# A graph attention layer on one core: opening and passage written out, values of 8 tiles made in the layer stage, c loaded in three parts

## What was changed

1. Opening: x is loaded on SyncE's queue right behind w_nat, its first four tiles in two loads; a1, a2 and w_t are issued by ScalarE. The scale of the columns W·a comes from the norm of a, not from that of W·a, and the norm of W from w_nat.
2. Layer stage: the order of every step is written out for each engine. Normalising goes to ScalarE (even tiles) and GpSimd (odd ones), with VectorE doing tiles 0 and 2. Turned tiles use three banks. VectorE also makes both values of the first 8 tiles. The first half of the spread of s comes behind projection 7. GpSimd makes the constants.
3. Passage: the least of -0.8 d is found by a spread transpose and one reduce. The exponential of c reads PSUM with that as its bias, with no scratch row, and g and p_scale are one exponential. An exponential with no user comes ahead of the passage.
4. c: VectorE transposes c_col in blocks of 32 x 32, GpSimd stores them in four pieces, and SyncE loads c in three parts of 512 KB each, with eight edge tiles behind each but the last.
5. First change of group: the rows are copied behind one high part, not two.

The core of the diff (the orders written out are cut to pieces of them):

```diff
-    BUSY_START, BUSY_SPLIT, BUSY_C = 6, 8, 5
+    BUSY_START, BUSY_SUMS, BUSY_SPLIT, BUSY_FIRST = 5, 1, 1, 1
...
-    BY_VECTOR = [0, 2] + list(range(4, T, 4))
-    BY_SCALAR = [1] + sorted([*range(5, T, 4), *range(6, T, 4)])
-    BY_GPSIMD = list(range(3, T, 4))
+    X_CHUNKS = [(0, 2), (2, 4)] + [(a, a + XB) for a in range(XB, T, XB)]
+    BATCHES = [(a, a + 2) for a in range(0, 2 * XB, 2)] + [(a, a + XB) for a in range(2 * XB, T, XB)]
+    BATCH_OF = {t: m for m, (a, b) in enumerate(BATCHES) for t in range(a, b)}
+    BY_VECTOR = [0, 2]
+    BY_SCALAR = [1, 3] + list(range(4, T, 2))
+    BY_GPSIMD = list(range(5, T, 2))
+    EARLY_V = U
...
             sp.dma_start(w_nat[:], w_v).then_inc(w_nat_loaded, 16)
-            for n, a in enumerate((a1, a2)):
-                sp.dma_start(a_sb[:, :, n], a.rearrange("(c p) -> p c", p=P),
-                             allow_slow_non_contiguous=True).then_inc(w_nat_loaded, 16)
-            sp.dma_start(w_f[:, :, 0:F], w_tv).then_inc(w_t_loaded, 16)
-            for m in range(T // XB):
-                sp.dma_start(x_sb[:, m * XB:(m + 1) * XB, :], x_v[:, m * XB:(m + 1) * XB, :])\
-                  .then_inc(x_loaded[m], 16)
+            for m, (t0, t1) in enumerate(X_CHUNKS):
+                sp.dma_start(x_sb[:, t0:t1, :], x_v[:, t0:t1, :]).then_inc(x_loaded[m], 16)
...
-            sp.wait_ge(c_turned_kept, 1)
-            sp.dma_start(c_flat, c_turned[:]).then_inc(c_flat_stored, 16)
-            sp.wait_ge(c_flat_stored, 16)
-            sp.dma_start(c_row[:, WG:N], c_flat.rearrange("t p -> (t p)")[WG:N].partition_broadcast(P))\
-              .then_inc(c_row_loaded, 16)
-            with sp.Fori(1, Q) as q:
-                load_tiles(0, q, False)
+            def load_c(g):
+                sp.dma_start(c_row[:, g * WG:(g + 1) * WG],
+                             c_flat.rearrange("t p -> (t p)")[g * WG:(g + 1) * WG].partition_broadcast(P))\
+                  .then_inc(c_row_loaded, 16)
+
+            load_tiles(0, 1, False)
+            sp.wait_ge(c_flat_stored, 16 * (P // T))
+            for g in range(1, NG):
+                load_c(g)
+                if 1 + g < Q:
+                    load_tiles(0, 1 + g, False)
...
+                if t == BY_GPSIMD[0]:
+                    pool.wait_ge(w_hi_ready, 2)
+                    nc.gpsimd.tensor_copy(w1_hi[:], w_hi[:, :, F:F + 1].to_broadcast([P, KC, P])).then_inc(w1_ready, 1)
+                if t == BY_GPSIMD[1]:
+                    pool.wait_ge(w_lo_ready, 2)
+                    nc.gpsimd.tensor_copy(w1_lo[:], w_lo[:, :, F:F + 1].to_broadcast([P, KC, P])).then_inc(w1_ready, 1)
+                if t == BY_GPSIMD[2]:
...
+            pool.wait_ge(c_blocks_ready, 1)
+            for b in range(P // T):
+                pool.dma_start(c_flat[:, b * T:(b + 1) * T], c_blocks[b * T:(b + 1) * T, :]).then_inc(c_flat_stored, 16)
...
+            for n, a in enumerate((a1, a2)):
+                act.dma_start(a_rows[n * KC:(n + 1) * KC, :], a.rearrange("(c p) -> c p", p=P)).then_inc(a_loaded, 16)
+            act.dma_start(w_f[:, :, 0:F], w_tv).then_inc(w_t_loaded, 16)
...
+            act.wait_ge(w_nat_loaded, 16)
+            nc.scalar.activation(squares[:], w_nat[:], ACT.Square, accum_out=sumsq[:, 0:1]).then_inc(sumsq_ready, 1)
+            act.wait_ge(a_kept, 1)
+            nc.scalar.activation(squares_a[:], a_sb[:].rearrange("p n c -> p (n c)"), ACT.Square, accum_out=sumsq[:, 1:2])\
+                .then_inc(sumsq_ready, 1)
+            std_of(0)
+            act.wait_ge(sumsq_summed, 1)
+            act.wait_ge(norm_tiny_ready, 1)
+            nc.scalar.activation(norms[:], ps[:, bank_n, 0:2], ACT.Sqrt, bias=norm_tiny[:, 0:1], scale=W_UP ** -2)\
+                .then_inc(norms_ready, 1)
+            act.wait_ge(w_t_loaded, 16)
+            act.wait_ge(w_scale_ready, 1)
+            nc.scalar.activation(w_hi[:, :, 0:F], w_f[:, :, 0:F], ACT.Copy, scale=w_scale[:, 0:1]).then_inc(w_hi_ready, 1)
+            std_of(1)
+            act.wait_ge(wa_done, 1)
+            act.wait_ge(wa_scale_ready, 1)
+            nc.scalar.activation(w_hi[:, :, F:FW], wa_in_psum, ACT.Copy, scale=wa_scale[:, 0:1]).then_inc(w_hi_ready, 1)
+            normalise(1)
+            split_hn_hi(0)
+            split_hn_hi(1)
+            normalise(3)
+            std_of(2)
+            split_hn_hi(2)
+            keep_h(0)
...
+            nc.scalar.activation(table_ready[:], eps_sb[:], ACT.Exp)
...
-                act.wait_ge(t_row_ready, m + 1)
-                nc.scalar.activation(c_row[:, part], t_row[:, part], ACT.Exp, scale=exp_scale[:, 4:5])\
-                    .then_inc(c_exp_ready, 1)
...
+            def exp_c(m):
+                k0, k1 = FIRST_PARTS[m]
+                bank, column = bank_s + k0 // CT, k0 % CT * P
+                act.wait_ge(s_spread, k0 // CT + 1)
+                nc.scalar.activation(c_row[:, k0 * P:k1 * P], ps[:, bank, column:column + (k1 - k0) * P], ACT.Exp,
+                                     bias=exp_bias[:, 0:1], scale=exp_scale[:, 4:5]).then_inc(c_exp_ready, 1)
...
+            act.wait_ge(c_bias_ready, 1)
+            exp_c(0)
+            act.wait_ge(gp_args_ready, 1)
+            nc.scalar.activation(gp[:], gp_args[:], ACT.Exp).then_inc(gp_ready, 1)
+            exp_c(1)
+            exp_c(2)
+            act.wait_ge(gp_ready, 1)
+            for m in range(len(FIRST_PARTS)):
+                first_hi_part(m)
+            act.wait_ge(h_kept, T - 1)
+            act.wait_ge(last_but_one_kept, 1)
+            nc.scalar.activation(c_col[:], h_sb[:, :, F], ACT.Exp, bias=exp_bias[:, 0:1], scale=exp_scale[:, 0:1])\
+                .then_inc(c_col_ready, 1)
...
-                    if not (last and u == U - 1):
+                    if u == U - 1 and not last or not first and u < U - 1:
                         values_hi(q * U + (u + 1))
-                    if first and u == 0:
-                        split_first_parts()
-                    else:
+                    if not (first and u == 0):
                         split_hi(u, q * U + u, q * U)
             tiles_group0(0, True, False)
...
+            def tiles_later(g, ahead):
                 for u in range(U):
-                    if u == AHEAD:
+                    if u == ahead:
...
+            tiles_later(1, 1)
+            with act.Fori(2, NG) as g:
+                tiles_later(g, AHEAD)
...
+            def value_hi(t):
+                dve.wait_ge(h_kept, t + 1)
+                nc.vector.tensor_copy(v_sb[:, t, 0, 0:F], h_sb[:, t, 0:F]).then_inc(v_hi_early, 1)
+
+            def value_lo(t):
+                dve.wait_ge(v_hi_early, t + 1)
+                nc.vector.tensor_tensor(v_sb[:, t, 1, 0:F], h_sb[:, t, 0:F], v_sb[:, t, 0, 0:F], ALU.subtract)\
+                    .then_inc(v_lo_ready, 1)
...
+            value_lo(2)
+            value_lo(3)
+            value_hi(6)
+            split_hn_lo(26)
+            split_hn_lo(27)
+            value_lo(4)
+            split_hn_lo(28)
+            value_lo(5)
+            split_hn_lo(29)
+            value_hi(7)
+            split_hn_lo(30)
+            value_lo(6)
+            value_lo(7)
...
+            dve.wait_ge(h_done, T - 1)
+            dve.wait_ge(d_step, 1)
+            nc.vector.scalar_tensor_tensor(out=d_lowest[:, 2:3], in0=ps[:, bank_h + (T - 2) % 2, F + 1:FW],
+                                           scalar=exp_scale[:, 4:5], in1=d_lowest[:, 1:2],
+                                           op0=ALU.mult, op1=ALU.min).then_inc(d_step, 1)
+            nc.vector.tensor_scalar(h_sb[:, T - 2, :], ps[:, bank_h + (T - 2) % 2, 0:FW], H_DOWN, None, ALU.mult)\
+                .then_inc(last_but_one_kept, 1)
+            dve.wait_ge(h_done, T)
+            dve.wait_ge(d_step, 2)
+            nc.vector.scalar_tensor_tensor(out=d_lowest[:, 3:4], in0=ps[:, bank_h + (T - 1) % 2, F + 1:FW],
+                                           scalar=exp_scale[:, 4:5], in1=d_lowest[:, 2:3],
+                                           op0=ALU.mult, op1=ALU.min).then_inc(d_part_ready, 1)
+            dve.wait_ge(d_turned, 1)
+            nc.vector.tensor_reduce(exp_bias[:], ps[:, bank_d, 0:P], AX.X, ALU.min).then_inc(c_bias_ready, 1)
+            dve.wait_ge(c_bias_ready, 1)
             dve.wait_ge(h_kept, T - 1)
-            link(nc.vector.tensor_reduce(d_most[:], h_sb[:, 0:T - 1, F + 1], AX.X, ALU.max))
-            dve.wait_ge(h_done, T)
-            nc.vector.scalar_tensor_tensor(out=d_part[:], in0=ps[:, bank_h + (T - 1) % 2, F + 1:F + 2], scalar=H_DOWN,
-                                           in1=d_most[:], op0=ALU.mult, op1=ALU.max).then_inc(d_part_ready, 1)
-            dve.wait_ge(d_turned, 1)
-            nc.vector.tensor_reduce(d_one[:], ps[0:1, bank_d, 0:P], AX.X, ALU.max).then_inc(d_one_ready, 1)
-            dve.wait_ge(d_spread, 1)
-
-            def t_row_part(k0, k1):
-                dve.wait_ge(s_spread, k0 // CT + 1)
-                bank, column = bank_s + k0 // CT, k0 % CT * P
```

(270 more changed lines are left out.)

183 lines of the change are left out of this document (83 added, 100 removed).

## The computation

```python
def _L0_gnn_ref(x, adj, W, a1, a2):
    h = x @ W.T
    src = h @ a1
    dst = h @ a2
    e = jax.nn.leaky_relu(src[:, None] + dst[None, :], negative_slope=0.2)
    e = jnp.where(adj == 0, jnp.float32(-9e15), e)
    attention = jax.nn.softmax(e, axis=1)
    return attention @ h

h = jnp.maximum(_layernorm(x, axis=-1), 0.0)
x = x + _L0_gnn_ref(h, adj, L0_gnn_W, L0_gnn_a1, L0_gnn_a2)
```

## Where the time went without the edit

| what | value |
|---|---|
| time, median of 3 runs (lowest to highest) | 403.71 us (402.9 to 403.84) |
| the profiled execution, its own time | 403.5 us |
| its span in the profile | 401.9 us |
| TensorE busy (PE) | 387.8 us, 96% of the span |
| VectorE busy (DVE) | 370.3 us, 92% |
| ScalarE busy (ACT) | 201.2 us, 50% |
| GpSimd busy (POOL) | 25.0 us, 6% |
| granted TensorE clock, mean | 0.999 |
| edge tile load, 512 KB, issue to landing, median | 4.7 us |
| load of c_row, 1536 KB, issue to landing | 6.8 us |
| low value v_sb (L586), VectorE, one of 32 | 414 ns |
| high value v_sb (L397), ScalarE, one of 32 | 400 ns |

### Profiler output for the unedited kernel

The page is one execution under the profiler, slowest core; times in us unless marked ns, Lnnn a source line. Parts: engine busy times, 40 slices in busy tenths (PEclk is TensorE's granted clock), DMA queues, the critical chain, the costliest instruction groups (busy, mean ns, idle before and its releaser), DMA issues.

```text
span 401.9 us, 9634 instructions
## 1 busy us (share of the span) xinstructions
PE 387.8 (96%) x3396; PEld 330.9 (82%) x3396; DVE 370.3 (92%) x489; ACT 201.2 (50%) x291; POOL 25.0 (6%) x41
## 2 busy tenths in 40 slices
PE   7899899899999999999999999999999999999995
PEld 6688578688888768888888888888888888888884
DVE  2999699999999999999999799999998799999965
ACT  3699865454555463444543724554445434444430
POOL 1323000000000013000000031000000220000000
PEclk9999999999999999999999999999999999999999
DMA  7920067655555477766666657666665576666503
GB/s 220 367 95 2 2 205 274 234 186 196 195 189 189 169 237 235 222 223 223 213 218 210 207 174 226 221 215 223 221 221 180 170 227 215 219 225 221 179 0 106
DMA packets 26261, 77.90 MB, mean 194 GB/s; under 512 B 3296, under 2 KB 8960, under 8 KB 26112
## 3 DMA queue, kind: packets, MB, share of 16 engines
q1 hardware_dynamic: 25088, 74.48, 57.3%
q0 software_dynamic: 1152, 3.15, 2.2%
HBM read 73.40 MB, written 4.21 MB: 193 GB/s over the span
## 4 chain that ended last, share of the span: by engine, by line
PE 62%; DVE 21%; issue 8%; DMA 5%; DVEq 2%; ACT 1%; SPq 1%; ACTq 0%
PE ps L821 58%; DVE p_lo L624 8%; DVE p_sb L617 3%; DVE v_sb L586 3%; DMA adj_sb<-adj_t 2%; DMA x_sb<-x 1%; DVE stats L490 1%; DMA c_flat<-c_turned 1%; PE ps L783 1%; DVEq L586 1%; DVE rows_sb L684 1%; PE ps L768 1%; PE ps L779 1%; PE ps L780 1%; DVE hnt_lo L506 1%
## 5 line engine op out<-in xcount | busy, mean ns | idle before, releaser
L821 PE MATMUL ps<-v_sb,p_hi 128*128 (+2 forms) x2048 | 253.1, 272 | 2.5 <-ACT p_hi L431 1.3
L419 ACT ACTIVATE p_hi<-p_sb,p_scale 128x1024 f16<-128x1024 f32 x127 | 145.7, 1149 | 171.0 <-DVE p_sb L617 147.7
L821 PEld LDWEIGHTS ps<-v_sb,p_hi 128*128 128x128 f16 x2048 | 197.8, 97 | 31.9 <-ACT rows_sb L443 2.4
L624 DVE SCALAR_TENSOR_TENSOR p_lo<-p_sb,p_scale,p_hi 128x1024 f16<-128x1024 f32 x128 | 163.2, 1276 | 7.6 <-ACT p_hi L419 7.6
L617 DVE SCALAR_TENSOR_TENSOR p_sb<-c_row,g_col,adj_sb 128x1024 f32<-128x1024 uint32 (+1 forms) x127 | 161.8, 1276 | 1.8 <-DMA adj_sb<-adj_t 1.8
L821 PE MATMUL ps<-v_sb,p_lo 128*128 (+1 forms) x1024 | 141.6, 273 | 3.0 <-DVE p_lo L624 3.0
L821 PEld LDWEIGHTS ps<-v_sb,p_lo 128*128 128x128 f16 x1024 | 97.2, 97 | 21.7 <-DVE p_lo L624 9.5
L338 POOL DMA_DIRECT2D out<-rows_sb x24 | 13.2, 550 | 275.7 <-DVE rows_sb L641 274.3
L490 DVE BATCH_NORM_STATS2 stats<-x_sb 128x6 f32<-128x256 f32 x32 | 12.6, 402 | 7.7 <-DMA x_sb<-x 7.7
L353 ACT ACTIVATE h_sb<-ps 128x258 f32<-128x258 f32 x32 | 12.2, 380 | 3.2 <-PE ps L783 2.2
L768 PE MATMUL ps<-ident,hn_sb 128*128 128x128 f32 x64 | 12.3, 279 | 1.4 <-DVE hn_sb L513 0.8
(11 more groups left out here) (89 smaller groups left out, 112.9 us busy)
## 6 DMA issues: line engine op xcount, KB each, us to landing
adj_sb<-adj_t SPq DMA_DIRECT2D x128, 512.0 KB, 4.7
x_sb<-x SPq DMA_DIRECT2D x8, 512.0 KB, 7.9
out<-rows_sb POOLq DMA_DIRECT2D x24, 128.0 KB, 2.6
c_row<-c_flat SPq DMA_DIRECT2D x1, 1536.0 KB, 6.8
out<-rows_sb SPq DMA_DIRECT2D x8, 128.0 KB, 1.8
w_nat<-w SPq DMA_DIRECT2D x1, 256.0 KB, 2.8
w_f<-w_t SPq DMA_DIRECT2D x1, 256.0 KB, 3.7
a_sb<-a SPq DMA_DIRECT2D x2, 1.0 KB, 3.0
```

Of the source, the lines that this page charges most:

```text
L419: nc.scalar.activation(p_hi[:, u % R, :], p_sb[:, u % R, :], ACT.Copy, scale=p_scale[:, bass.ds(t, 1)])\
L624: nc.vector.scalar_tensor_tensor(out=p_lo[:, u % R, :], in0=p_sb[:, u % R, :], scalar=p_scale[:, bass.ds(t, 1)], in1=p_hi[:, u % R, :], op ...
L821: return nc.tensor.matmul(ps[:, k, 0:width], part[:, u % R, k * P:(k + 1) * P], v_sb[:, bass.ds(t, 1), v, 0:width], start=start, stop=stop ...
```

## Expected

It took TensorE, VectorE and ScalarE as nearly full in the layer stage and VectorE as pacing the first group. Savings 3.0 + 2.0 + 2.5 + 1.7 + 0.8 = 10.0 us, shaded to 9.5, gave 394.2 us, range 391.3 to 398.0.

## On the chip

The kernel now needs 1.8% less time.

The changed kernel took 396.24 us (395.43 to 397.42), the kernel before 403.67 us (402.9 to 403.84) in the runs beside it: ratio 0.9823, 95% interval 0.9806 to 0.984. The profiled execution took 395.43 us, its span is 393.8 us.

What follows compares the result with a forecast made beforehand.

Steps and rivals of the forecast that it cites:

- Passage: Between last projection and first product: chain loses a matmul step, scratch row, exp and table load, 5.7 to 3.7 us, saving 2.0.
- Values and edges in the first group: First group: eight tiles without VectorE's low value save 2.5 us; loading tiles between c's parts removes the edge stall, 1.7.
- Change of group: First change of group: copying rows one high part earlier saves 0.8 us of TensorE's 0.94 us wait.
- Opening and layer stage: Start to last projection: earlier x and norm of a bring the first projection forward; layer-stage changes cancel, 3.0 us kept.
- Gains that overlap: Whole kernel: gains of VectorE and TensorE overlap, so the 10.0 us sum is shaded to 9.5.
- The rival: Layer-stage order locks three engines, 0.4 us per tile; c's loads delay edges: 19 us lost, 413 us; slower 0.03.

## Review

### Why the prediction held in direction and missed two of its steps

The change saved 7.4 us in one measurement (403.67 to 396.24) and 6.1 us in a second (403.64 to 397.58). The forecast was 9.5 (394.2 us, range 391.3 to 398.0), so the direction and the range held and the gain came out smaller, by 2.1 us in one measurement and 3.4 us in the other. If faster means by 2% or more, the 1.8% of the first measurement is the outcome to which the forecast gave 0.02 and not 0.95. The main cause of the gain: from the passage to the seventh tile of the second group the end is set by a chain on VectorE that has no slack, and the change takes work and waits out of it. In the changed kernel's first group, from 47 to 130 us, VectorE waits for nothing. Measured from the start of the last projection's low part the kernel takes 352.6 us and not 358.0, the same in four profiles. What comes ahead of it gained 2.7 us in the first profile and 0.9 us or less in five others. The values and the change of group were each put back by themselves; the passage and the opening were not, and their shares are read from the traces.

- **Passage, 2.0 us forecast.** The first product came 4.1 us behind the start of the last projection's low part, it was 6.1: 2.05 us. Right.
- **Values and edges in the first group, 2.5 and 1.7 us forecast.** TensorE's lead over the kernel before grew from 4.7 to 8.9 us over the group, 4.2 us. With the values of the 8 tiles put back into the first group the kernel took 399.65 us beside 397.58, and 2.5 us more behind the last projection, as forecast. The other 1.7 us is what the stall of 1.77 us for edges left when it went. The forecast had its cause in part: it wanted the edges between the parts of c, but with c in one load of 1536 KB at the new place, eight edge tiles later and with its store on another queue, there was no stall either, and the time was 397.95 us, the same within the scatter. Loading in parts is worth nothing at that place. At the old place the store held up the issue of the next edges to 62.39 us, and they landed 8.9 us later, where the median there is 4.9; which of the two would have been enough was not tried.
- **Change of group, copying the rows one high part earlier, 0.8 us forecast as saved: wrong, it costs 0.9.** The forecast took TensorE's visible wait of 0.94 us for the rows for one that sets the end. VectorE reaches the change of group with no lead and then has 8 rows to scale beside its tiles; TensorE waits for its low part of the seventh tile in either kernel (0.36 us at 160.62 and at 152.55). The earlier copy makes ScalarE's second high part later, and VectorE waits 0.75 us for it. With the copy put back behind two high parts the kernel took 396.23 us beside 397.58, 0.9 us of it behind the last projection. The same edit alone on the kernel before gave 404.33 us beside 403.63, ratio 1.0012 (0.9997 to 1.0027): no gain, and by the time alone no sure loss either. The loss rests on the traces.
- **Opening and layer stage, 3.0 us forecast: near in the first profile, too much in the five others.** There the last projection's low part started at 41.24 us, it was 43.91: 2.7 us. The first projection had gained 3.5 there, and the layer stage gave 0.8 back. The forecast had its additions and savings cancel; the sixteen value operations alone cost 0.6 us, as from the ninth projection to the last one's low part took 21.1 us without them and 21.7 with them. In five more profiles with this opening or a reordered one it started at 43.03 to 43.99, so that 0.9 to -0.1 us was left. Two things differ: when the load of tiles 2 and 3 lands (statistics from 6.3 to 8.2 us), and how long TensorE runs at its lower pace, 0.64 us and not 0.38 for two matmuls, up to 10.5 us in one and to 13.5 to 15.7 in the others. The forecast took both from one trace of a kernel whose own slow stretch fell on filler matmuls. The Trainium skill, "TensorE: Matmul & The Clock Gate", Part 1 on the clock gate, says that the point at which the pace rises differs from run to run, and that the slow start costs under 1% of a usual span. The traces agree: the pace rose at 10.5 to 15.7 us, and this and the landing of the load together put 2.8 us between the earliest and the latest last projection, 0.7% of 396. That the first profile came near the forecast is therefore in part luck. What decides the point was not found: putting the scale of W ahead of the statistics of tiles 2 and 3 brought the first turn to 7.57 us and left the time at 397.39.
- **Gains that overlap.** The forecast took off 0.5 us for overlap. The steps as measured in the first profile need none: 2.7 + 2.05 + 4.2 - 0.8 = 8.15 us, beside 8.1 us between the two profiled spans.

The rival, a layer stage locked by its written order and edges held up by c's three loads, did not come: from 12 us to the end of the layer stage TensorE had waits of 0.24, 0.43 and 0.30 us, and VectorE never waited for edges.

### What to carry to other kernels

Find the engine that sets the end by the last wait after which all waits stop, and follow its own chain back; a wait of another engine ahead of that point is worth nothing, and moving work to remove it can lengthen the chain. Move work out of that chain into a stage where its engine has gaps, and check the stage it moves to by its length, not by its busy share. A gain in the first ten microseconds is to be read from several executions, since loads and TensorE's pace differ there by more than the gain.

### What the runs showed of the hardware

- TensorE's granted clock was 0.51 from 47.8 to 51.0 us, the lower of its two levels (1.2 and 2.4 GHz), in the changed kernel's second profile; TensorE had been idle for 2.2 us up to 47.1. The first profile had the same idle time and a clock of 1.00 behind it. It cost nothing at the end: from the last projection on both took 352.6 us.
- In the opening the granted clock reads 1.00 (in the window from 10 to 13 us) while two matmuls take 0.64 us, in the same profile: there the duration of the matmuls tells the pace, and the column does not.
- One broadcast load of 1536 KB landed 6.8 and 8.8 us after its issue in two profiles where its queue had stood still before it, and 10.4 us after it among edge loads. The first edge loads issued behind it took about 9 us in either place, against a median of 4.7 to 4.9.
